# A six-block decoder layer pair: state space steps moved between the scores of the cross attention

## The chip, the cores and the metric

The kernel runs on one core of one Trainium2 chip. The metric is the time of one execution on the device in microseconds (us); lower is better. Before the change it is 467.51 us, the median of 3 runs (467.5 to 468.56).

A core has five engines, each with its own program in its own order: TensorE (PE in the rows; PEld is its weight load), VectorE (DVE), ScalarE (ACT), GpSimd (POOL) and SyncE (SP, which here only issues transfers). They meet by semaphores.

## The reference, cut to what matters

The input `x` is 4 x 256 x 128 (batch, position, feature). Six blocks add to it, each on its layer norm:

```python
x = x + mamba(norm(x))                     # a state space block
x = x + xattn(ctx, norm(x), mask)          # cross attention, 8 heads of 64
x = x + recurrent(norm(x))                 # a gated cell over the 4 batches
x = x + attn(norm(x))                      # causal attention with rotation, 16 heads of 8
x = x + autocorrelation(norm(x), ctx, ctx) # by Fourier transforms, top 5 delays
x = x + experts(norm(x))                   # 16 experts, 4 of them per row, and a shared one
```

The state space block projects each row to gates, values, B, C and step sizes, convolves over four positions, applies SiLU, forms `Y = (C B^T * decay) x` with `decay = exp(min(cum_i - cum_j, 0))`, multiplies with SiLU of the gates, normalises by the root of the mean square and projects back. In the cross attention the queries come from the rows of `x` ("latents", 256 per batch), keys and values from the context and the latents together (512 per batch). Queries and keys are divided by their lengths in each head, so each row needs the sum of squares of each head and a root:

```python
q, k = l2norm(q) * q_scale, l2norm(k) * k_scale
sim = einsum('bhid,bhjd->bhij', q, k) * 8;  out = softmax(sim) @ v
```

The experts compute `silu(x @ w_in) * (x @ v_in) * share`, where `share` is the row's routing weight for the expert (0 for all but four), and project with `w_out`.

## The kernel before, in words

Rows lie on the 128 partitions: eight tiles of 128 rows, two for each batch. Everything is in SBUF from the first stage on. PSUM has eight banks: four take turns for what ScalarE reads (`act_bank`), four for what VectorE reads (`vec_bank`); TensorE waits before it writes a bank until its last reader is done. Weights are loaded by SyncE early, and in later groups when a region is free.

The order of the work is written out by hand as three lists of steps, `ORDER` (line 310), `AORDER` (360) and `EORDER` (382). Each engine's program runs through the same list and issues its own part of each step, in this order; a step that is moved in the list moves in the queues of all engines. A name like `("head", 2, 5)` is a step, a kind (0: key row of the context, 1: key row of the latents, 2: query row) and a tile.

Steps of `ORDER`:
- `in` (two halves p, six chunks c): projection (TensorE, line 518); for the four convolved chunks a first tap on ScalarE (943), three more on VectorE (1199, 1201), then SiLU on ScalarE (935). `context`, `value`: transposes and value products (450).
- One batch of the state space block: `front` (transposes, C B^T and broadcasts of the running sums on TensorE, 548 to 560; scaled values, mask and differences on VectorE, 1217 to 1231; the Exp on ScalarE, 970), `decay` (1237), `back` (Y on TensorE, 567; gating on VectorE, 1243 to 1247; a square on ScalarE, 975), `out` (projection, 576 and 580; GpSimd's root, 1515; the residual on VectorE, 1255, statistics, 1108 to 1111, and GpSimd's root for two norms in one, 1519 to 1525), `rows2` (the normed rows, 1117), `latent` (their transposes).
- One row tile of the cross attention: `head` (product, 462; copy to one of two row buffers `hrows` by VectorE, 1159; square by ScalarE, 906), `sum` (sums of squares by head on VectorE, 1165, and the root on GpSimd, 1500), `norm` (for a query row, the scaling by its root, 1180), `turn` (four transposes, 473, and a copy by ScalarE). The roots of key rows are applied as the scale of the Exp.
- `sim` (scores of two heads, 600; eight Exp on ScalarE, 989), `den` (softmax sums, 612, and half of the product with the values, 483), `pv` (the other half), `result` (projection, 623, norm and residual), then for the recurrent cell `rows3`, `turn3`, `gates` (657, 660), `cell`.

In `ORDER` before, all twelve `in` come first, then the state space block of batches 0, 1, 2 and the front of 3 with the rows of batch 0 between, and then a loop over pairs of heads with lags (`sim` of heads h and h+1, `den` and `pv` of the four heads before), into which the rows of the next batch are set. At the end of the loop come the products of the autocorrelation that need only the context: `corr_rows` (492), `corr_vo` (638), `corr_spectra` (500), and then the last products of the recurrent cell (667, 668).

The attention after it (`AORDER`) first prepares all four batches: norm, transposes, queries and keys and their rotated twins (686), the rotation on VectorE (1341, 1344), a split of each into two halves of half precision (ScalarE copy 1026, GpSimd subtraction 1536), a spread into stripes of 32 rows (703) with copies on ScalarE and, with a bias, on VectorE (1348). Then come the scores; their row maxima (1361, 1362) are taken in a first pass of the scores of each batch.

`EORDER` sets the second half of the autocorrelation (`queries`, `spectra`, `delays`, `weights`, `mix`, `out5`) between the `up` steps of the experts: two products (836, 838), the SiLU (1079), the product with the gate (1462), then the routing weights spread over the rows by a product (843) and a second multiplication (1465). `choose` (1432 to 1450) finds the four experts of each row, `choice` transposes the weights (849), `down` projects (857).

## Time and profile before

| | us |
|---|---|
| median of 3 runs | 467.51 (467.5 to 468.56) |
| the profiled execution | 463.83 |
| its span, first to last instruction | 462.0 |
| TensorE busy | 377.5 (82%) |
| VectorE busy | 263.8 (57%) |
| ScalarE busy | 210.7 (46%) |
| GpSimd busy | 96.8 (21%) |
| mean granted TensorE clock | 0.934 of full |

Busy time is what an engine's instructions cover; an engine that waits in its program for a semaphore is idle. The chain of work that ended last is followed back from the last instruction, at each step to what released it; TensorE has 57% of it, VectorE 23%, GpSimd and ScalarE 6% each.

### The profile page before, as it was taken

The numbers are of one execution on the slowest core, as the hardware profiler recorded it, in microseconds if no ns is written. First come the engines' busy times: TensorE is split into PE (matmuls) and PEld (weight loads), VectorE is DVE, ScalarE is ACT, GpSimd is POOL, SyncE is SP. The second block draws the span as 40 slices with busy tenths as digits, with TensorE's granted clock in tenths as the row PEclk, the third lists the DMA queues.
The fourth block names the chain that finished last, engine by engine and source line by source line (L and its number), as shares of the span: only waits on it lengthen the run. The fifth ranks groups of instructions, "written<-read, shape, count | busy, mean of one in ns | idle before, by whom it ended". The sixth has DMA issues, their size and how long they took to land.

```text
span 462.0 us, 7572 instructions
## 1 busy us (share of the span) xinstructions
PE 377.5 (82%) x2866; PEld 233.2 (50%) x2866; DVE 263.8 (57%) x701; ACT 210.7 (46%) x399; POOL 96.8 (21%) x152
## 2 busy tenths in 40 slices
PE   0989658489799599789987958888988787998997
PEld 0645535355456356456647624245555464446437
DVE  2789977646273535532533166946864646775461
ACT  1598522358567285456523305236666332323220
POOL 3300335627146033400101033500000020010000
PEclk9999988799999799989999979859999976899999
DMA  8200000004000000000004000000000000000000
GB/s 300 95 0 0 2 1 1 0 1 138 0 1 1 0 2 1 2 0 3 1 1 154 1 1 1 0 1 1 3 0 4 0 2 0 1 1 3 20 1 23
DMA packets 4786, 8.90 MB, mean 19 GB/s; under 512 B 400, under 2 KB 3600, under 8 KB 4368
## 3 DMA queue, kind: packets, MB, share of 16 engines
q1 hardware_dynamic: 4752, 8.43, 5.3%
q8 instruction: 23, 0.38, 0.3%
q14 instruction: 11, 0.09, 0.1%
HBM read 7.90 MB, written 0.52 MB: 18 GB/s over the span
## 4 chain that ended last, share of the span: by engine, by line
PE 57%; DVE 23%; POOL 6%; ACT 6%; issue 4%; DMA 2%; SPq 0%; DVEq 0%; ACTq 0%
PE ps L600 5%; PE ps L483 4%; POOL rnk L1500 4%; PE ps L462 4%; PE ps L857 4%; PE ps L836 4%; PE ps L838 3%; DVE regA L1199 3%; PE ps L722 3%; PE ps L473 2%; PE ps L686 2%; PE ps L612 2%; PE ps L450 2%; DMA cx<-in_ctx 2%; ACT regA L1043 2%
## 5 line engine op out<-in xcount | busy, mean ns | idle before, releaser
L989 ACT ACTIVATE regA<-ps,shift,rnk 128x256 f32<-128x256 f32 x80 | 38.3, 575 | 9.1 <-PE ps L600 9.1
L1500 POOL TENSOR_TENSOR rnk<-ssq,half 128x8 f32<-128x8 f32 x24 | 40.5, 1689 | 2.0
L1485 POOL TENSOR_SCALAR rtmp<-mv 128x2 f32<-128x2 f32 x24 | 5.4, 227 | 145.6 <-DVE mv L1111 145.1
L1043 ACT ACTIVATE regA<-ps 128x768 f32<-128x768 f32 (+1 forms) x42 | 26.3, 657 | 16.7 <-PE ps L736 16.6
L473 PE MATMUL ps<-w_k,regB 128*128 128x128 f32 x96 | 17.2, 324 | 20.1 <-DVE regB L1180 19.5
L888 ACT ACTIVATE regA<-ps 128x256 f32<-128x256 f32 (+2 forms) x44 | 20.9, 500 | 27.4 <-PE ps L748 16.4
L1361 DVE TENSOR_REDUCE regA<-ps 128x2 f32<-128x512 f32 (+1 forms) x37 | 22.8, 615 | 14.1 <-PE ps L732 13.6
L1079 ACT ACTIVATE regA<-ps 128x512 f32<-128x512 f32 x18 | 10.7, 597 | 43.1 <-PE ps L836 43.1
L722 PE MATMUL ps<-regA 128*128 128x256 bf16 x128 | 23.0, 297 | 5.3 <-ACT regA L888 3.1
L473 PEld LDWEIGHTS ps<-w_k,regB 128*128 128x128 f32 x96 | 12.9, 165 | 27.0 <-DVE regB L1180 21.8
L1173 DVE TENSOR_TENSOR regA<-ps,regA 128x256 f32<-128x256 f32 x16 | 6.8, 425 | 31.7 <-PE ps L483 31.4
L989 ACT ACTIVATE regB<-ps,shift,rnk 128x256 f32<-128x256 f32 x48 | 23.4, 580 | 3.3 <-PE ps L600 3.3
L440 PE MATMUL ps<-w_k,urow 128*128 128x128 f32 x40 | 8.8, 348 | 17.6 <-DVE urow L1117 12.4
L888 ACT ACTIVATE regB<-ps 128x512 f32<-128x512 f32 (+1 forms) x25 | 11.8, 490 | 22.7 <-PE ps L690 10.7
L836 PE MATMUL ps<-uT,regB 128*128 128x512 f32 x36 | 21.3, 676 | 0.0
L1125 DVE TENSOR_TENSOR x<-x,ps 128x256 f32<-128x256 f32 x16 | 6.6, 410 | 25.5 <-PE ps L857 12.0
L1159 DVE COPY regB<-ps 128x512 f32<-128x512 f32 x24 | 16.3, 688 | 8.4 <-PE ps L462 8.4
L1499 POOL TENSOR_SCALAR ssq<-ssq 128x8 f32<-128x8 f32 x16 | 4.1, 253 | 75.7 <-DVE ssq L1165 74.9
L462 PE MATMUL ps<-w_x,uT 128*128 128x512 f32 x32 | 17.7, 678 | 2.4 <-DVE uT L1274 2.4
L1280 DVE RECIPROCAL regA<-ps 128x256 f32<-128x256 f32 x8 | 14.0, 1745 | 9.8 <-PE ps L612 9.8
L838 PE MATMUL ps<-uT,regB 128*128 128x512 f32 x36 | 19.4, 622 | 0.0
L857 PE MATMUL ps<-regB,regA 128*128 128x128 f32 x144 | 16.6, 276 | 2.9 <-DVE regA L1465 2.9
(284 smaller groups left out, 950.0 us busy)
## 6 DMA issues: line engine op xcount, KB each, us to landing
regB<-in_e SPq DMA_DIRECT2D x1, 1736.0 KB, 6.6
w_x<-in_xw SPq DMA_DIRECT2D x1, 1219.0 KB, 11.1
w_k<-in_k SPq DMA_DIRECT2D x1, 1157.0 KB, 6.5
regA<-in_h SPq DMA_DIRECT2D x1, 544.0 KB, 4.9
w_m<-in_m SPq DMA_DIRECT2D x1, 530.0 KB, 7.3
w_f<-in_f SPq DMA_DIRECT2D x1, 514.5 KB, 9.1
x<-in_x SPq DMA_DIRECT2D x1, 512.0 KB, 4.2
cx<-in_ctx SPq DMA_DIRECT2D x1, 512.0 KB, 8.6
```

The lines of the kernel that those rows point to most:

```text
L462: pe.matmul(t, (uT[0] if s else cnT)[:, tile // 2, tile % 2 * P:(tile % 2 + 1) * P], w, start=True, stop=True).then_inc(vec_full, 1)
L473: last = pe.transpose(t[:, c * P:(c + 1) * P], hrows[:, u % 2, c * P:(c + 1) * P], ident)
L600: last = pe.matmul(banks[r][:, kt % 2 * 256:(kt % 2 + 1) * 256], keys[rows, :], qT[rows, c, at:at + S], start=True, stop=True)
L722: pe.matmul(t[:, at:at + 2 * P].rearrange("p (m k) -> p m k", m=2), KB["ident"], KB[name].unsqueeze(1).broadcast_to([P, 2, P]), start=True ...
L836: pe.matmul(t, w1, uT[0][:, 2 * p:2 * p + 2, :], start=True, stop=True).then_inc(act_full, 1)
L838: pe.matmul(t, w3, uT[0][:, 2 * p:2 * p + 2, :], start=True, stop=True).then_inc(vec_full, 1)
L857: last = pe.matmul(t[:, hf * P:(hf + 1) * P], hid[:, k, at:at + P], G["w_out"][:, k * P:(k + 1) * P], start=(k == 0), stop=(k == HC - 1))
L888: act.activation(dst, src, ACT.Copy, scale=scale).then_inc(act_free, 1)
L989: last = act.activation(pT[n % XH][:, 2 * v + kt, :], scores[:, kt, :], ACT.Exp, bias=shift[:, 1:2], scale=rnk[:, v, 2 * b + kt, n % XH:n ...
L1043: act.activation(pT1[:, (b - 4) % 3, g:g + of.stop - of.start, :], scores[:, :, 0:3 * P], ACT.Exp, scale=1.0 / 11.3125)\
L1361: vec.tensor_reduce(mx[:, b, 1, i, heads], scores[:, :, 0:S], AX.X, ALU.max)
L1500: pool.tensor_tensor(rnk[:, s, tile, :], ssq[:, s, tile, :], half[:, 0:XH], ALU.pow).then_inc(rnk_ready, 1)
```

## The change

The lists are written anew, and steps are split so that their parts can stand apart:
- `sum` keeps VectorE's part; GpSimd's root is the step `root`. `front` loses its Exp to `grow`; `out` loses root, residual and statistics to `gain`; SiLU of the convolution is `silu`.
- Before the scores there are now only the first half of `in`, the state space block of batch 0 with the second half of `in` between its steps, batch 1 up to `back`, and the rows of batch 0, the query rows ahead of the latents' key rows. The block's batches 2 and 3, context tiles 2 and 3 and the last context values go into the loop over heads, in front of the score products' consumers (`FIRST`) or behind (`LAST`).
- Rows of the context are copied by ScalarE (after a square read from PSUM), not VectorE. Row buffers differ by kind: `hrows` for queries and late context rows, parts of `urow` for key rows of the first four tiles, `yg` and `ysq` for late latent rows. `yg` and `ysq` lie at new places.
- At the end of `ORDER` the gates come before `corr_vo`; the first half of the last recurrent products is opened in a step `open`; the second half of `corr_vo` and the spectra come behind the last recurrent products.
- The attention prepares batches 0 and 1 before the first scores, 2 and 3 between the scores. The first two subtractions are VectorE's, the bias copies of the second half ScalarE's. GpSimd's fills come before its roots of this norm, VectorE's weight casts before its residuals.
- The second multiplication of the experts is a step `weigh`, in place, later than `up`; `down` starts with the shared expert and waits for each expert's part singly.

```diff
-        for n, (p, c) in enumerate([(p, c) for p in range(2) for c in (2, 3, 4, 5, 0, 1)]):
-            ORDER.append(("in", p, c))
+        for n, c in enumerate((2, 3, 4, 5, 0, 1)):
+            ORDER.append(("in", 0, c))
...
+            if n >= 2:
+                ORDER.append(("silu", 0, n))
             ORDER.append(("context", n, 0) if n < B else ("value", 0, n - B))
...
+        ORDER += [("in", 1, 2)] + each("head", 0, 0) + [("front", 0, 0), ("in", 1, 3)] + each("turn", 0, 0) + [("grow", 0, 0), ("decay", 0, 0)]
+        ORDER += [("in", 1, 4), ("value", 0, 2), ("back", 0, 0), ("in", 1, 5), ("value", 0, 3), ("out", 0, 0)] + each("sum", 0, 0) + [("gain", 0, 0)]
+        ORDER += [("silu", 1, c) for c in (2, 3, 4, 5)] + [("in", 1, 0), ("value", 0, 4), ("in", 1, 1), ("value", 0, 5), ("front", 1, 0), ("grow", 1, 0)]
+        ORDER += [("rows2", 0, 0), ("latent", 0, 0)] + each("root", 0, 0) + each("head", 2, 0) + each("sum", 2, 0) + each("root", 2, 0)
+        ORDER += each("head", 1, 0) + [("decay", 1, 0)] + each("turn", 1, 0) + each("norm", 2, 0) + each("sum", 1, 0) + each("root", 1, 0)
+        ORDER += each("turn", 2, 0) + [("back", 1, 0)]
+
+        FIRST = {0: [("out", 1, 0), ("gain", 1, 0)], 2: [("latent", 1, 0)], 4: [("back", 2, 0)], 6: [("rows2", 2, 0)], 8: [("latent", 2, 0)],
+                 10: [("out", 3, 0), ("gain", 3, 0)], 16: [("latent", 3, 0)]}
+        LAST = {0: each("head", 0, 1), 1: [("rows2", 1, 0), ("front", 2, 0)] + each("value", 1, 0), 2: [("grow", 2, 0)] + each("turn", 0, 1) + each("sum", 0, 1),
+                3: each("head", 2, 1) + [("decay", 2, 0)] + each("sum", 2, 1) + each("root", 2, 1) + [("value", 0, 6), ("value", 0, 7)],
+                4: each("head", 1, 1) + each("norm", 2, 1), 5: [("out", 2, 0)] + each("turn", 1, 1) + [("gain", 2, 0)] + each("turn", 2, 1),
+                6: [("front", 3, 0)] + each("sum", 1, 1) + each("root", 0, 1) + each("root", 1, 1) + each("value", 1, 1),
...
-            t = vec_bank(("kr", u))
+            t = vec_bank(("kr", u)) if s else act_bank(("kr", u))
...
-                act.activation(squares[u % 2], hrows[:, u % 2, :], ACT.Square).then_inc(sq_ready, 1)
+                act.activation(squares[u % 2], row if s else pbank(for_act, ("kr", u)), ACT.Square).then_inc(sq_ready, 1)
+                if s == 0:
+                    act.activation(row, pbank(for_act, ("kr", u)), ACT.Copy).then_inc(act_free, 1)
...
-                    if h == 0:
-                        act.wait_ge(rnk_ready, max(UNIT[s, t] for s in range(2) for t in (2 * b, 2 * b + 1)) + 1)
                     for v in range(2):
+                        if h == 0:
+                            act.wait_ge(rnk_ready, max(ROOT[v, 2 * b], ROOT[v, 2 * b + 1]) + 1)
...
+        AORDER = [("scores", 0, 0), ("scores", 0, 1), ("turn4", 1, 0), ("scores", 1, 0), ("qk", 1, 0), ("scores", 1, 1), ("qk", 1, 1), ("lead", 1, 0)]
+        AORDER += [("scores", 2, 0), ("av", 2, 0), ("lead", 1, 1), ("scores", 2, 1), ("av", 3, 0), ("scores", 3, 0), ("st", 1, 0), ("scores", 3, 1), ("st", 1, 1)]
...
+            for b in range(2):
+                residual(("hrow", b), b)
+                var(4, b, x)
+            residual(("hrow", 2), 2)
+            rows(4, 0, x)
+            residual(("hrow", 3), 3)
+            rows(4, 1, x)
+            vec.wait_ge(r_in, 16)
+            turn_products(0, 0)
+            turn_sum(0, 0)
+            turn_products(0, 1)
+            rest(0)
+            turn_sum(0, 1)
+            var(4, 2, x)
+            rest(1)
+            var(4, 3, x)
...
+        EORDER = [("rows5", 1, 0), ("up", 0, 8), ("turn5", 1, 0), ("up", 0, 0), ("queries", 1, 0), ("up", 0, 1), ("choose", 0, 0), ("spectra", 1, 0)]
+        EORDER += [("up", 0, 2), ("delays", 1, 0), ("up", 0, 3), ("weights", 1, 0), ("up", 0, 4), ("choice", 0, 0), ("mix", 1, 0), ("up", 0, 5)]
+        EORDER += [("out5", 1, 0), ("up", 0, 6), ("weigh", 0, 0), ("rows6", 1, 0), ("up", 0, 7)] + [("weigh", 0, c) for c in (1, 2, 3)]
+        EORDER += [("turn6", 1, 0)] + [("weigh", 0, c) for c in (4, 5, 6, 7)] + [("logits", 1, 0), ("up", 1, 8), ("choose", 1, 0), ("down", 0, 0)]
+        EORDER += [("up", 1, 0), ("down", 0, 1), ("up", 1, 1), ("choice", 1, 0), ("up", 1, 2)]
+        EORDER += [step for c in range(3, 8) for step in (("weigh", 1, c - 3), ("up", 1, c))]
+        EORDER += [("weigh", 1, c) for c in (5, 6, 7)] + [("down", 1, 2), ("down", 1, 3)]
...
-                        for k in range(HC):
+                        for k in (8, *range(8)):
+                            vec_has(("cw", p, k) if k < 8 else ("vin", p, 8))
```

## Rows read from the trace of the kernel before

**Rows 1.** Windows: length, busy PE, PEld, DVE, ACT, POOL (instructions), PEclk, DMA, GB/s.

```profile
42.80:94.80 52.00, 35.15 (x202) 24.70 (x202) 41.00 (x95) 18.74 (x27) 22.53 (x33) 0.87 0.00 1
94.80:236.40 141.60, 123.81 (x1216) 76.51 (x1216) 67.12 (x144) 85.96 (x174) 42.07 (x59) 0.96 0.04 12
236.40:264.70 28.30, 24.05 (x158) 18.51 (x154) 7.92 (x25) 9.39 (x21) 1.87 (x4) 1.00 0.18 64
264.70:302.60 37.90, 27.23 (x126) 12.30 (x124) 28.54 (x69) 9.37 (x21) 14.99 (x18) 0.84 0.00 1
...
381.00:462.00 81.00, 71.10 (x304) 41.61 (x304) 44.44 (x134) 20.16 (x33) 2.80 (x6) 0.93 0.03 7
```

**Rows 2.** Chain of waits up to the first scores: start, length, what.

```profile
80.19 1.66 POOL rnk L1500
...
88.17 0.70 DVE regB L1180
...
92.91 1.82 PE ps L450 x4
...
94.74 1.93 PE ps L600 x16
```

**Rows 3.** Windows around three stops of TensorE in the loop of scores.

```profile
113.60:121.00 7.40, 4.10 (x34) 1.97 (x27) 3.44 (x6) 2.81 (x6) 4.04 (x4) 1.00 0.00 0
150.80:161.00 10.20, 5.33 (x18) 2.86 (x14) 5.83 (x14) 1.97 (x3) 0.93 (x2) 0.67 0.00 0
193.00:203.00 10.00, 5.12 (x25) 2.94 (x18) 6.17 (x15) 2.19 (x4) 0.93 (x2) 0.83 0.00 0
```

**Rows 4.** Chain of waits behind a stop, and from the recurrent step on.

```profile
155.78 1.97 PE ps L473 x8
...
157.75 3.24 PE ps L450 x4
...
251.44 1.79 PE ps L638 x16
...
255.82 5.15 PE ps L500 x12
...
260.97 0.43 PE ps L667 x2
...
272.13 5.97 PE ps L686 x8
...
281.05 3.70 PE ps L686 x8
...
450.95 8.32 PE ps L857 x72
```

**Rows 5.** Windows of one front, back and out (VectorE), front and out (TensorE).

```profile
79.00:82.82 3.82, 1.54 (x16) 1.21 (x16) 3.82 (x13) 0.81 (x2) 3.41 (x6) 1.00 0.01 2
83.90:85.52 1.62, 0.00 (x0) 0.00 (x0) 1.57 (x4) 0.43 (x1) 1.54 (x3) 1.00 0.00 0
74.30:76.64 2.34, 2.34 (x11) 1.30 (x11) 1.42 (x7) 0.00 (x0) 0.70 (x1) 1.00 0.00 0
75.95:78.62 2.67, 2.43 (x17) 1.83 (x15) 2.63 (x8) 0.04 (x1) 1.48 (x5) 1.00 0.01 3
...
102.10:103.90 1.80, 1.80 (x18) 1.76 (x17) 0.76 (x2) 1.26 (x2) 0.00 (x0) 1.00 0.00 0
```

**Rows 6.** Groups of instructions by line: count, busy us, mean ns, idle before.

```profile
L1159 DVE COPY regB<-ps 128x512 f32<-128x512 f32 x24 | 16.3, 688 | 8.4 <-PE ps L462 8.4
...
L1237 DVE TENSOR_TENSOR regA<-regA 128x1536 f32<-128x1536 f32 x4 | 7.0, 1752 | 0.4 <-ACT regA L970 0.4
```

**Rows 7.** Timeline of ScalarE around one table load.

```profile
402.39 1.28 ACT L1079 ACT_TABLE_LOAD   x1
403.68 0.60 ACT L1079 ACTIVATE regA<-ps 128x512 f32<-128x512 f32 x1
```

**Rows 8.** Timeline of TensorE in the expert stage: wait and releaser in brackets.

```profile
390.13 0.62 PE L849 MATMUL ps<-regA 128*48 128x128 bf16 x4 [2.68 <-DVE regA L1450]
```

More of the change, by code:

```diff
@@ L319, in each @@
             return [(step, s, 2 * b), (step, s, 2 * b + 1)]
-        ORDER += [("front", 0, 0)] + each("head", 0, 0) + [("decay", 0, 0), ("front", 1, 0)] + each("turn", 0, 0) + each("sum", 0, 0)
-        ORDER += [("back", 0, 0)] + each("head", 0, 1) + [("decay", 1, 0), ("out", 0, 0), ("front", 2, 0)] + each("turn", 0, 1)
-        ORDER += [("back", 1, 0), ("rows2", 0, 0), ("latent", 0, 0)] + each("sum", 0, 1) + each("head", 1, 0) + [("decay", 2, 0)]
-        ORDER += each("turn", 1, 0) + [("out", 1, 0)] + each("head", 2, 0) + each("sum", 1, 0) + [("front", 3, 0)] + each("sum", 2, 0)
@@ L343, in decoder @@
-            if b < 2:
-                ORDER += {6: each("head", 0, k + 1), 7: each("turn", 0, k + 1) + each("sum", 0, k + 1)}.get(h, [])
+            ORDER += LAST.get(n, [])
             if b >= 1:
@@ L492, in corr_rows, with corr_vo @@
                     last = pe.matmul(t[:, hf * P:(hf + 1) * P], src, C1["w" + name], start=True, stop=True)
+                last.then_inc(act_full, 1)
+            def corr_vo(bp):
+                t = act_bank(("vo", bp))
+                for i in range(2):
+                    for hf in range(2):
+                        at = (2 * i + hf) * P
+                        last = pe.matmul(t[:, at:at + P], vr[:, hf, 2 * bp + i, :], C1["wo"], start=True, stop=True)
                 last.then_inc(act_full, 1)
@@ L1207, in _ @@
                     own("cum")
-                elif kind == "head":
+                elif kind == "head" and b:
                     head_copy(b, c)
@@ L1317, in _ @@
                     vec.wait_ge(cell_ready, b + 2)
-            for b in range(B):
-                residual(("hrow", b), b)
-                var(4, b, x)
             vec.wait_ge(a_in, 16)
@@ new lines, in turn_sum, with rest @@
+            def turn_sum(p, k):
+                own(("qk", p, k, 1))
+                vec.tensor_tensor(rot[:, k, 0, :], rot[:, k, 0, :], rot[:, k, 1, :], ALU.add).then_inc(rope_ready, 1)
+            def rest(k):
+                vec.wait_ge(lead_ready, k + 1)
+                vec.tensor_tensor(qh[:, k, 1, 0:512], rot[:, k, 0, :], qh[:, k, 0, 0:512], ALU.subtract).then_inc(first_rest, 1)
+            for b in range(2):
+                residual(("hrow", b), b)
+                var(4, b, x)
+            residual(("hrow", 2), 2)
@@ new lines, in _ @@
+            rows(4, 0, x)
[10 more added lines that the diff above has]
+            var(4, 3, x)
+            for j in range(4):
+                full(("st", 0, 1, j))
+                vec.tensor_scalar(kst[:, j, 0:512], pbank(for_vec, ("st", 0, 1, j)), K["sixteen"], None, ALU.add).then_inc(vec_free, 1)
@@ L1510, in _ @@
             for kind, b, c in ORDER:
-                if kind == "sum":
+                if kind == "root":
                     head_root(b, c)
@@ L1546, in _ @@
             pool.sem_inc(gpad_set, 1)
+            for b in range(B):
+                norm_root(4, b)
             for kind, b, i in LORDER:
-                if kind == "out":
+                if kind == "lead":
+                    pool.wait_ge(lead_ready, 3 + i)
+                    pool.tensor_tensor(qh[:, i, 1, 512:1024], rot[:, i, 0, :], qh[:, i, 0, 512:1024], ALU.subtract).then_inc(rest_ready, 1)
+                elif kind == "out":
                     norm_root(5, b)
```

306 lines of the change are left out of this document (168 added, 138 removed).

## The prediction

> **What bounds the kernel now.** I read the busy time by stage first, then the chain of waits, then the timeline around each place where TensorE stops. In the stages [rows 1] the reader is to see that no engine bounds all of the span. From 42.8 to 94.8 us VectorE is busy 41.0 of 52.0 us and TensorE only 35.15: this is the state space block, and VectorE's queue sets its pace. From 94.8 to 236.4 us (cross attention) TensorE is busy 123.81 of 141.6 us. From 264.7 to 302.6 us (the opening of the second attention) VectorE has 28.54 of 37.9 us. In the expert stage, 381 to 462 us, TensorE has 71.10 of 81.0 us.
>
> The chain [rows 2] shows why the first scores start at 94.74 us only: a queue of roots on GpSimd (80.19 us and on; four stand in a row, at 1.7 to 2.0 us each), then the scaling of the query rows on VectorE (88.17), their transposes, the second half of batch 2's output step, two value products (92.91), and then the scores. The same pattern comes back before batches 1, 2 and 3: three windows [rows 3] hold 27.6 us in which TensorE is busy 14.55, so 13.05 of the 17.8 us that it idles between 94.8 and 236.4 lie there. After such a stop it runs at the lower of its two clocks (granted 0.67 in the second window): eight transposes take 1.97 and two value products (four pieces) 3.24 us [rows 4], where the latter cost 1.82 at full clock [rows 2].
>
> **The change, part by part.**
>
> *Before the first scores.* Batches 2 and 3 of the state space block, context tiles 2 and 3 and the last two context values move behind the first scores; K rows of the context are squared and copied by ScalarE. VectorE's queue ahead of the first scores loses: two fronts at 3.82, one back at 1.57, two outs with gain and statistics at 1.42 [rows 5], two decays at 1.75 and four row copies at 0.69 [rows 6], and two sums, not shown singly, estimated at the price of the copy, 0.69, since they read as many elements. That is, in this order, 7.6 + 1.6 + 2.8 + 3.5 + 2.8 + 1.4 = 19.7 us. The taps of the second half of the input projection stay ahead, but now stand between the steps of batch 0. VectorE's waits in this stretch (52.0 - 41.0 = 11 us) I keep, so the first scores come at 94.7 - 19.7 = 75.0 us. GpSimd doesn't bind: before the first scores it has 22.5 of 52 us now [rows 1] and loses two outs and two roots.
>
> New waits here: the tap of the last convolution chunk stands behind the square of batch 0's gated rows on ScalarE and so holds VectorE for about one square (0.6) and one tap, and the SiLU of the second half falls between two Exp steps: two more table loads, 1.28 us each by the load in [rows 7]. All lie on ScalarE, busy 18.74 of 52 us; hidden they cost 0, on the path about 4 us. I take 0 inside the waits kept above, and hold 4 for the range.
> The Trainium skill (ScalarE: Activation LUTs, "Rules for kernel authors" and "What ACT_TABLE_LOAD costs") speaks against this: group by table set, since a switch costs 2.66 us, load and drain. The trace shows the load, 402.39 to 403.67, and the next activation at 403.68 [rows 7], so no drain; by the page two switches on the path would add 5.3 and not 2.6 us, and the sum would be 2.7 us higher where they are on it.
>
> *The loop of scores.* TensorE's work in it grows by what moved: two outs at 1.80, two fronts at 2.43, one back at 1.54 [rows 5], two K rows (at the value products' 1.82, the same shape [rows 2]), their transposes (1.0, half of 1.97 at the lower clock [rows 4]), four values (twice 1.82 [rows 2]): 3.6 + 4.9 + 1.5 + 1.8 + 1.0 + 3.6 = 16.4 us. Its busy time becomes 123.8 + 16.4 - 2.4 (the half-clock excess of the two groups in [rows 4]) = 137.8. Idle: the 4.7 us outside the three windows stay. The stops should mostly go: a root is its own step now, queries get their roots and scaling ahead of the K rows, and every row has a buffer that no query waits for. I leave 3 of 13 us, since in the first eight heads two Mamba batches share the four banks and ScalarE. So 137.8 + 4.7 + 3 = 145.5, from 75.0 to 220.5, against 236.4: **-16 us**. ScalarE (85.96 us here now) gets about 13 more (two Exp of 1.5, squares, copies, values at 0.6, by the 0.60 in [rows 7]): 99 of 146 us, no bound. Bounds: if the stops all stay, -6; if all idle goes, -24. The five weight loads on SP wait for batch 3's statistics, which move into the loop; their first reader stands at its end, so nothing waits.
>
> *The tail of the recurrent step.* The projection of the values stood between the last transpose and the last gates (1.79); gates go first now, and about 1.3 is spared. The spectra (5.15) stood before the last product, while the cell needed about half of that: 2.6 spared. Four products of 0.43 are opened early: 1.7. One half of the projection (0.9) is put before the transposes [rows 4]. Sum -4.7.
>
> *The second attention's opening.* Only half of the batches is prepared before its first scores; the rest goes between scores, four bias steps go to ScalarE, two subtractions come to VectorE, and the weight casts run while VectorE waits. VectorE's 28.54 us [rows 1] become 28.5 - 0.7 - 2.8 + 1.4 = 26.4 (casts, bias steps and subtractions at the copy's 0.69 [rows 6]; the subtraction, whose halved output no row shows, might be 0.3 to 1.2, so the sum moves by 1). The first four products ran at the lower clock, 5.97 against 3.70 [rows 4], after TensorE had idled; now two spectra precede them. Waits were 9.4 us; I leave 7, for the start must still pass transposes, products, copy, subtraction, spread one behind the other. 33.4 against 37.9: -4.5. With the tail **-9 us**; bounds -4 (the queue gains nothing but the tail) and -14 (no waits). GpSimd's fills move ahead of its roots, into a stretch in which it is busy 1.87 of 28.3 us [rows 1]; were they late, the rows would start up to 2 us later.
>
> *Experts.* The products with the routing weights no longer stand right behind each up step, so the up steps need not wait for the routing: the stop of 2.68 us at 390.13 [rows 8] goes. VectorE's routing block, which made this stop, now stands before its products of the spectra, though, and may delay the step after them by as much as it delays TensorE now; I take 1 us; the instructions are as many as before. Of TensorE's 9.9 us of idle time [rows 1], some 2.7 lie behind its last product (450.95 and 8.32 on [rows 4], to 462.0). I take 2.7 - 1, and of the other 4.5 us and the half-clock excess there (about 4 by the ratio in [rows 4]) half, 4.3: **-6 us**; bounds +1 and -11.
>
> Sum: -16 - 9 - 6 = -31. The profiled execution took 463.83 us (span 462.0): 432.8. It was 3.7 us below the median of the timed runs, 467.51; on that footing the forecast is **436.5 us**.
>
> **Rivals.**
> (a) *The start doesn't come earlier by that much.* Batch 0 still runs front, decay, back, out, gain, rows, latent, query, root, scaling, transposes in a line, now with four chunks of taps and the second SiLU between. For it: every step but the taps is a handoff. Against: VectorE was full there, not waiting. With 8 us of the 19.7 lost and the stops half kept (3.5 more), it gives 448.
> (b) *All stops go and the clock stays up*: 8 more in the loop, 4 more in the two later stages: 424.
> (c) *Slower.* TensorE works in program order, and the loop now has, for batches 1 to 3, 27 steps of preparation and seven of the state space block, each able to hold the scores behind it. Before, a wrong place cost as in [rows 3]. From a mean of 31/34 = 0.9 us for each the whole gain is gone; at 1.2 us they cost 41 us, 10 more than the gain: 477. For it: the three stops are of this kind. Against: a root with its scaling takes about 5 us by [rows 2], and the steps stand one to three pairs of heads ahead of their use, each pair with 138/16 = 8.6 us of TensorE's work.
> (d) *Nothing comes of it*: the moved 16.4 us of TensorE work fill the loop while the first scores start only that much earlier: about 467, with the gains of the later stages lost too.
>
> **Numbers.** Forecast 0.55 (own range 428 to 444), (a) 0.20, (b) 0.12, (c) 0.09, (d) 0.04. The range of 8 in 10 leaves out (c), (d) and half of (b): 424 to 456. What a measurement here can tell from no change is about 0.3%. Faster: forecast, (a) and (b), 0.87; same 0.03; slower 0.10, with (c) and a part of (d).
>
> **What would show it.** Right: first scores at 71 to 79 us; the last scores' stage ending near 221; no idle of 3 us or more ahead of a batch's first scores; two table loads more on ScalarE before the first scores; VectorE's waits from the first residual of the recurrent step to the last row maximum at 7 us, not 9.4, and that stretch at some 33 us; TensorE without a stop of 2 us between the expert steps. Wrong: first scores after 85 us, TensorE under 90% busy in the loop with transposes or an out step waiting on VectorE, or ScalarE above 85% there.

## The result, and the profile after

The changed kernel takes 434.94 us (median; 433.95 to 435.4), the kernel before beside it 468.03 us; the ratio is 0.930, with a 95% interval of 0.926 to 0.933. So it is 33 us faster, and the forecast of 436.5 us was 1.6 us too high.

| mark (us from the span's start) | before | after | length of the stage that ends here: before, after | difference | forecast |
|---|---|---|---|---|---|
| first scores | 94.7 | 74.9 | 94.7, 74.9 | -19.8 | -19.7 |
| third batch's gates, the end of the loop of scores | 236.4 | 218.7 | 141.7, 143.8 | +2.1 (with the start: -17.7) | +3.8 (-16) |
| first residual of the recurrent step | 264.8 | 245.4 | 28.3, 26.7 | -1.6 | -4.7 |
| last row maximum of the second attention's opening | 302.3 | 279.2 | 37.6, 33.8 | -3.8 | -4.5 |
| first up step of the experts | 381.8 | 355.9 | 79.4, 76.7 | -2.7 | 0 |
| end of the span | 462.0 | 432.2 | 80.2, 76.3 | -3.9 | -6 |

The profiled execution after took 433.95 us, before 463.83. The sum of the stages is -29.8 us (lengths and differences are taken from unrounded marks); on the medians it is 33, because the profiled execution before lay 4.2 us below its median and the one after 1.0 below its own.

The windows by stage of the kernel after answer to [rows 1] (columns as there):

```profile
42.80:75.00 32.20, 23.51 (x104) 13.94 (x106) 22.50 (x45) 15.76 (x24) 15.29 (x20) 0.84 0.00 1
75.00:218.70 143.70, 135.12 (x1317) 85.72 (x1317) 81.81 (x182) 95.78 (x191) 51.89 (x73) 1.00 0.04 12
218.70:245.40 26.70, 20.67 (x142) 17.25 (x143) 9.79 (x29) 7.57 (x18) 8.31 (x10) 0.94 0.19 68
245.40:279.40 34.00, 29.93 (x137) 13.63 (x136) 26.17 (x64) 11.87 (x26) 6.51 (x10) 0.95 0.00 1
279.40:355.90 76.50, 64.50 (x776) 41.99 (x774) 45.49 (x153) 43.61 (x84) 4.67 (x10) 0.97 0.01 2
355.90:432.20 76.30, 67.90 (x301) 40.62 (x300) 42.74 (x134) 19.41 (x33) 2.80 (x6) 0.94 0.03 7
```

To be read in them: ahead of the first scores VectorE's busy time falls from 41.0 to 22.5 us, and the stage by 19.8. In the loop TensorE is busy 135.12 of 143.7 us and idles 8.6 (17.8 before); the forecast had 137.8 and 7.7. From 245.4 to 279.4 VectorE waits 7.8 us; the forecast left 7.

The last two stages before, between the same marks:

```profile
302.60:381.77 79.17, 67.75 (x773) 43.15 (x773) 45.34 (x153) 42.22 (x81) 4.67 (x10) 0.91 0.01 1
381.77:462.00 80.23, 70.33 (x301) 40.84 (x300) 44.44 (x134) 19.39 (x33) 2.80 (x6) 0.93 0.03 7
```

In the attention loop (the upper line) TensorE needs 3.2 us less after for about as many products (67.75 to 64.50), at a granted clock of 0.97 and not 0.91, and its idle time did not fall (11.4 to 12.0 us). In the expert stage (the lower line) it needs 2.4 us less for the same 301 products, and its idle time falls by 1.5 us.

The chain of waits up to the first scores after (start, length, what), which answers to [rows 2]:

```profile
65.18 1.65 POOL rnk L1603
...
70.58 0.70 DVE regB L1258
...
72.44 1.06 PE ps L602 x4
...
74.94 1.93 PE ps L635 x16
```

The chain has kept its form: root on GpSimd, scaling of the query rows on VectorE, then TensorE up to the scores (where the value products stood are now the products of batch 1's back step). It is the same chain with two roots in it and not four. Of the 19.8 us by which it ends earlier, 15.0 lie ahead of its first root, 2.6 in the roots and 2.2 behind them.

In the loop of scores the three stops of [rows 3] are gone. The longest idle times of TensorE between 100 and 218 us after are 1.49 and twice 1.38 us (timeline of TensorE; the idle time ahead of an instruction and what ended it in brackets):

```profile
117.62 1.13 PE L635 MATMUL ps<-regA 64*128 64x256 f32 x8 [1.49 <-ACT regB L965]
...
173.59 1.26 PE L499 MATMUL ps<-w_k,regB 128*128 128x128 f32 x8 [1.38 <-DVE regB L1258]
```

Before, two of its stops were these (same view, kernel before):

```profile
155.78 1.97 PE L473 MATMUL ps<-w_k,regB 128*128 128x128 f32 x8 [4.87 <-DVE regB L1180]
...
198.31 1.97 PE L473 MATMUL ps<-w_k,regB 128*128 128x128 f32 x8 [4.88 <-DVE regB L1180]
```

### The profile page after: what moved, and what is told of

It is laid out like the page before. It is cut to its first block, busy times and chain, and to the rows that moved or that the text cites. A ratio compares the mean times of both kernels' runs of the same rounds, so it can differ in the third digit from the quotient of the medians.

```text
span 432.2 us, 7572 instructions
## 1 busy us (share of the span) xinstructions
PE 368.3 (85%) x2866; PEld 229.3 (53%) x2866; DVE 256.8 (59%) x691; ACT 217.9 (50%) x413; POOL 97.3 (23%) x150
## 4 chain that ended last, share of the span: by engine, by line
PE 62%; DVE 19%; ACT 9%; POOL 3%; issue 3%; DMA 2%; SPq 0%; ACTq 0%; DVEq 0%
PE ps L635 5%; PE ps L509 5%; PE ps L908 4%; PE ps L484 4%; PE ps L647 3%; PE ps L888 3%; PE ps L890 3%; PE ps L768 2%; PE ps L553 2%; DMA cx<-in_ctx 2%; ACT regA L1110 2%; PE ps L658 2%; ACT regB L1061 2%; PE ps L472 2%; PE ps L689 2%
## 5 line engine op out<-in xcount | busy, mean ns | idle before, releaser
L1110 ACT ACTIVATE regA<-ps 128x768 f32<-128x768 f32 (+1 forms) x42 | 26.3, 657 | 14.9 <-PE ps L782 14.8
L768 PE MATMUL ps<-regA 128*128 128x256 bf16 x128 | 20.8, 275 | 5.9 <-ACT regA L939 3.2
L1190 DVE TENSOR_SCALAR urow<-x,mv,rstd 128x128 f32<-128x128 f32 x48 | 15.0, 397 | 12.0 <-POOL rstd L1628 6.3
L1563 DVE TENSOR_TENSOR regA<-regA,ps 128x512 f32<-128x512 f32 x18 | 12.4, 686 | 16.1 <-PE ps L890 15.8
L635 PE MATMUL ps<-regA 64*128 64x256 f32 x128 | 17.1, 384 | 2.2 <-ACT regB L965 1.5
L635 PE MATMUL ps<-regA,regB 64*128 64x256 f32 x128 | 18.1, 402 | 0.0
L908 PEld LDWEIGHTS ps<-regB,regA 128*128 128x128 f32 x144 | 16.7, 193 | 2.0 <-issue 1.3
L1198 DVE TENSOR_TENSOR x<-x,ps 128x256 f32<-128x256 f32 x16 | 6.6, 414 | 18.5 <-PE ps L908 9.5
L1589 POOL TENSOR_TENSOR rstd<-rtmp,half 128x2 f32<-128x2 f32 x24 | 17.1, 714 | 2.0
```

What stands on the lines that cost most here:

```text
L635: last = pe.matmul(banks[r][:, kt % 2 * 256:(kt % 2 + 1) * 256], keys[rows, :], qT[rows, c, at:at + S], start=True, stop=True)
L768: pe.matmul(t[:, at:at + 2 * P].rearrange("p (m k) -> p m k", m=2), KB["ident"], KB[name].unsqueeze(1).broadcast_to([P, 2, P]), start=True ...
L908: last = pe.matmul(t[:, hf * P:(hf + 1) * P], hid[:, k, at:at + P], G["w_out"][:, k * P:(k + 1) * P], start=(k == 8), stop=(k == 7))
L1110: act.activation(pT1[:, (b - 4) % 3, g:g + of.stop - of.start, :], scores[:, :, 0:3 * P], ACT.Exp, scale=1.0 / 11.3125)\
```

## The experiments

**What is the work of the state space block worth beside the scores?** Its steps from `front` to `gain` for batches 1 to 3 that the change moved behind the first scores are put ahead of them again; its rows for the attention (`rows2`, `latent`) stay where they are, and nothing else changes (the same steps are taken out of `FIRST` and `LAST`).

```diff
-        ORDER += each("turn", 2, 0) + [("back", 1, 0)]
...
+        ORDER += each("turn", 2, 0) + [("back", 1, 0), ("front", 2, 0), ("out", 1, 0), ("gain", 1, 0), ("grow", 2, 0), ("decay", 2, 0)]
+        ORDER += [("back", 2, 0), ("front", 3, 0), ("out", 2, 0), ("gain", 2, 0), ("grow", 3, 0), ("decay", 3, 0), ("back", 3, 0), ("out", 3, 0), ("gain", 3, 0)]
...
-        FIRST = {0: [("out", 1, 0), ("gain", 1, 0)], 2: [("latent", 1, 0)], 4: [("back", 2, 0)], 6: ...
+        FIRST = {2: [("latent", 1, 0)], 6: ...
```

> The changed kernel with all of the state space steps of batches 2 and 3 and the rest of batch 1 back ahead of the first scores: on VectorE three outs at 1.42, two fronts at 3.82, two backs at 1.57 and two decays at 1.75, 18.5 us; on TensorE 13 us leave the loop. Theory: VectorE's queue sets the first scores, which come at 90 to 93 in place of 74.9 us, and the loop gets shorter by 11 to 13 us, so 438 to 442 against 434.9. Rival: the start is set by waits, which the moved steps fill: first scores at 83 to 85 and the whole 431 to 434; or the loop keeps its length: 450 and more.

Measured: 452.47 us, ratio 0.9655 (0.962 to 0.969), 16.8 us slower than the changed kernel. (Each kernel was timed beside the kernel before anew; differences between kernels are those of the ratios, times 468 us.) The first scores come at 105.06 us, 30 later and not 18.5; the loop of scores is 11.8 us shorter, as expected. The expected total of 438 to 442 us was missed by that wrong start. The windows of this kernel (columns as in [rows 1]) and one of two like stops of TensorE:

```profile
75.00:105.00 30.00, 17.97 (x118) 15.30 (x114) 18.25 (x47) 4.85 (x5) 10.48 (x17) 0.73 0.00 1
105.00:237.00 132.00, 125.25 (x1206) 75.51 (x1206) 63.53 (x135) 90.99 (x186) 43.51 (x56) 0.98 0.04 13
```

```profile
84.75 1.13 PE L603 MATMUL ps<-regA,cx 128*64 128x256 f32 x4 [5.05 <-DVE regA L1316]
```

In the 30 us that came in, VectorE is busy 18.25, as the price list of [rows 5, 6] says, but no engine is full: each step of a batch is released by another engine, TensorE runs at a granted clock of 0.73 and twice waits 5 us. Ahead of the scores the steps cost their latency, 30 us; beside them they cost about 12 us of the loop, 9.9 of them TensorE's busy time (135.12 for 125.25). The rival that waits would absorb them is refuted. The order tried is not that of the kernel before, which kept the back and out steps of batch 3 behind its first scores and reached them at 94.7.

**What made the three stops?** First I took the distance as the cause: the preparation of batch 3 is pushed into the two pairs of heads ahead of its first scores.

```diff
-                14: each("head", 0, 3), 15: each("turn", 0, 3) + each("sum", 0, 3),
-                16: each("head", 2, 3), 17: each("sum", 2, 3) + each("root", 2, 3), 18: each("head", 1, 3) + each("norm", 2, 3),
-                19: each("turn", 2, 3) + each("turn", 1, 3) + each("sum", 1, 3), 20: each("root", 0, 3) + each("value", 1, 3), ...
+                20: each("head", 0, 3) + each("turn", 0, 3) + each("sum", 0, 3),
+                21: each("head", 2, 3) + each("sum", 2, 3) + each("root", 2, 3),
+                22: each("head", 1, 3) + each("norm", 2, 3) + each("turn", 2, 3) + each("turn", 1, 3), ...
```

> The changed kernel with the preparation of batch 3 of the cross attention (rows, roots, scaling, transposes) pushed into the last two pairs of heads ahead of its first scores. Theory of the stops: most of the gain in the loop is that these chains no longer end right ahead of a batch's first scores; pushed back, one stop of 4 to 8 us returns before the first scores of batch 3, by the 13.05 us over three stops of the kernel before: 439 to 443 against 434.9. Rival: VectorE, ScalarE and GpSimd have slack in the loop and nothing shows: 434 to 436.

Measured: 436.76 us, ratio 0.9337 (0.932 to 0.935). TensorE waits no longer at the query transposes than in the changed kernel, 1.38 us (timelines of TensorE, and of VectorE at the last normalisation of an output ahead of them):

```profile
185.60 1.26 PE L500 MATMUL ps<-w_k,regB 128*128 128x128 f32 x8 [1.38 <-DVE regB L1259]
```

```profile
169.37 0.73 DVE L1378 TENSOR_SCALAR regA<-ps,regA 128x128 f32<-128x128 f32 x2 [1.15 <-POOL regA L1590]
...
184.86 1.28 DVE L1259 TENSOR_TENSOR regB<-regB,rnk 128x512 f32<-128x512 f32 x2
```

The theory fell: no stop of 4 us came back. The time is 1.9 us higher by the ratios. In the profiled execution, the fastest of the seven, the first residual of the recurrent step comes 1.9 us later too (247.28 for 245.39), but 1.2 of that is the second group of the last gates at half clock (2.73 us for 1.55), and the stages behind it make it up (span 432.3 for 432.2). The loop itself is 0.7 us longer, so no more than that is shown to come from the place of batch 3.

The trace of the kernel before says more. VectorE, ahead of the stop that ends at 155.78, is held by the root of the statistics of batch 0's output, which stood on GpSimd behind the roots of two query tiles. Timelines of GpSimd and of VectorE, kernel before:

```profile
145.34 1.67 POOL L1500 TENSOR_TENSOR rnk<-ssq,half 128x8 f32<-128x8 f32 x1
...
147.30 1.67 POOL L1500 TENSOR_TENSOR rnk<-ssq,half 128x8 f32<-128x8 f32 x1
...
149.37 0.71 POOL L1486 TENSOR_TENSOR regA<-regA,half 128x2 f32<-128x2 f32 x1
```

```profile
150.11 0.73 DVE L1295 TENSOR_SCALAR regA<-ps,regA 128x128 f32<-128x128 f32 x2 [3.72 <-POOL regA L1486]
...
152.94 1.72 DVE L1280 RECIPROCAL regA<-ps 128x256 f32<-128x256 f32 x1
...
155.04 1.28 DVE L1180 TENSOR_TENSOR regB<-regB,rnk 128x512 f32<-128x512 f32 x2
```

From 146.4 to 155.0 VectorE waits 3.72 us and normalises that output, then takes a reciprocal of 1.72; the scaling of the query rows (line 1180), for which TensorE waits, is queued behind it all. The stop at 198.31 is alike. The first of the three, ahead of batch 1, is not: there the scaling itself waits up to 1.56 us for the queries' roots (TensorE 1.71 and 1.59 us), with no output ahead of it, and no run takes it apart. So for the stops of batches 2 and 3 two causes were left: the place of the roots on GpSimd (A), or the place of the queries behind the normalisation on VectorE (B). For A, the roots of batches 1 to 3 go back to their sums:

```diff
-                8: each("turn", 0, 2) + each("sum", 0, 2) + each("head", 2, 2), ...
+                8: each("turn", 0, 2) + each("sum", 0, 2) + each("root", 0, 2) + each("head", 2, 2), ...
...
-                10: each("head", 1, 2) + each("norm", 2, 2), 11: each("turn", 2, 2) + each("turn", 1, 2) + each("sum", 1, 2),
+                10: each("head", 1, 2) + each("norm", 2, 2), 11: each("turn", 2, 2) + each("turn", 1, 2) + each("sum", 1, 2) + each("root", 1, 2),
```

> The changed kernel with the roots of batches 1 to 3 back right behind their sums, as GpSimd had them, so that two key roots (2 us each) stand ahead of the root of each output's statistics. Theory A (the place of the roots made the stops): VectorE is held 2 to 4 us at the output's normalisation in place of 1.14, and TensorE stops again: 439 to 443 against 434.9. Theory B (the stops were there because the query rows stood behind that normalisation on VectorE; now they are turned before it): VectorE is held as long, but TensorE has nothing queued behind it: 434 to 436.5.

Measured: 435.48 us, ratio 0.930 (0.927 to 0.933), no change. VectorE is held longer at the output of batches 0 and 1 (2.25 and 1.70 us, 1.14 in the changed kernel), and TensorE's stops are the same. Timeline of VectorE in this kernel:

```profile
144.55 0.73 DVE L1377 TENSOR_SCALAR regA<-ps,regA 128x128 f32<-128x128 f32 x2 [2.25 <-POOL regA L1589]
```

For B, on top of that, the scaling and transposes of the queries of batches 2 and 3 go right behind the normalisation of an output (the cut shows batch 2):

```diff
-                10: each("head", 1, 2) + each("norm", 2, 2), 11: each("turn", 2, 2) + each("turn", 1, 2) + ...
-                12: [("rows2", 3, 0)] + each("value", 1, 2), ...
+                10: each("head", 1, 2), 11: each("turn", 1, 2) + ...
+                12: each("norm", 2, 2) + each("turn", 2, 2) + [("rows2", 3, 0)] + each("value", 1, 2), ...
```

> The roots of batches 1 to 3 behind their sums as in the earlier try (which moved the time by nothing), and for batches 2 and 3 also the scaling of the query rows and their transposes put behind the step that normalises the output of the batch two before, as the kernel before had them on VectorE. Theory B (the stops came from query rows queued behind that normalisation): two stops of 3 to 5 us come back at the query transposes, with half clock behind them: 441 to 446 against 434.9. Rival (separate row buffers or the earlier start made them go): 435 to 437.

Measured: 444.34 us, ratio 0.950 (0.946 to 0.954), 9.5 us slower. Both stops are back. Timelines of TensorE and VectorE in this kernel:

```profile
148.31 1.97 PE L499 MATMUL ps<-w_k,regB 128*128 128x128 f32 x8 [4.44 <-DVE regB L1258]
...
190.61 1.72 PE L499 MATMUL ps<-w_k,regB 128*128 128x128 f32 x8 [3.54 <-DVE regB L1258]
```

```profile
142.65 0.73 DVE L1377 TENSOR_SCALAR regA<-ps,regA 128x128 f32<-128x128 f32 x2 [3.47 <-POOL regA L1589]
...
147.58 1.28 DVE L1258 TENSOR_TENSOR regB<-regB,rnk 128x512 f32<-128x512 f32 x2
```

The stops are of 4.44 and 3.54 us, and behind the first the transposes take 1.97 us, the half clock of [rows 4]. So "queries prepared first" is the part that removes these two stops; roots as steps of their own add nothing that was measured once the queries are ahead. That standing right behind the output is what counts, another run suggests: with batch 3 pushed back (above) its query rows were scaled behind one too, but 14.8 us after its normalisation (169.37 and 0.73, then 184.86), and TensorE waited 1.38 us. Separate row buffers allow that order; without them it wasn't tried.

**Why did the recurrent step give 1.6 us and not 4.7?** The timelines of GpSimd, VectorE and TensorE after:

```profile
232.47 1.80 POOL L1633 MEMSET regA<- 128x2048 f16 x1
```

```profile
232.55 1.87 DVE L1190 TENSOR_SCALAR urow<-x,mv,rstd 128x128 f32<-128x128 f32 x2 [1.14 <-POOL rstd L1589]
```

```profile
234.47 0.44 PE L679 MATMUL ps<-w_k,urow 128*128 128x128 f32 x2 [4.36 <-DVE urow L1190]
...
235.43 2.93 PE L689 MATMUL ps<-uT,w_f 128*128 128x256 f32 x6 [0.52 <-DVE uT L1395]
```

The first fill, moved ahead, starts 0.08 us before VectorE's two normalisations; these take 1.87 us where two took 0.60 elsewhere (248.06 in the same trace), and TensorE waits for them. Then the first products of the last gates run at half clock for a part. In the experiment the fills wait until those rows are written.

```diff
+            pool.wait_ge(ln_rows, 4 * 3 + B)
             after(pool.memset(mneg, 0.0))
```

> The changed kernel with GpSimd's three fills (1.80 us each, from 232.47 us) held back until VectorE has written the last normalised rows of the recurrent step. Theory: the first fill slows VectorE's two normalisations from 0.60 to 1.87 us, on the path; without it -1.3 us, and a further -1.5 if the shorter stop of TensorE (3.1 in place of 4.4 us) leaves its clock up: 432 to 434 against 434.9. Rival: the 1.87 us come from something else (the same rows, the same 1.87), or the fills then collide with the gate arithmetic and delay the second attention's roots: 435 to 436.

Measured: 431.9 us, ratio 0.924 (0.922 to 0.927), some 2.6 us better than the change; the size is uncertain by about 2 us, since two intervals meet in it. In the profiled execution the rows take 0.60 us, the stop is 3.09:

```profile
233.59 0.60 DVE L1190 TENSOR_SCALAR urow<-x,mv,rstd 128x128 f32<-128x128 f32 x2 [1.14 <-POOL rstd L1589]
```

```profile
234.25 0.44 PE L679 MATMUL ps<-w_k,urow 128*128 128x128 f32 x2 [3.09 <-DVE urow L1190]
...
235.21 2.04 PE L689 MATMUL ps<-uT,w_f 128*128 128x256 f32 x6 [0.52 <-DVE uT L1395]
...
237.05 2.70 PE L692 MATMUL ps<-regA 128*128 128x256 f32 x6
```

The clock stayed low for a part of the gates in this execution too (2.04 and 2.70 us for two groups of six). So the stage is only 1.0 us shorter in it (219.67 to 245.44), and the 1.7 us by which its span is shorter lie behind the residual, where nothing was changed (the experts take 75.1 us for 76.3): the fill's hold of 1.27 us is shown, the rest of the 2.6 is not shown to be its work. To see what this is worth, the stop is filled with products that write the same result again, with the fills held back as before:

```diff
                     last = pe.matmul(t[:, hf * P:(hf + 1) * P], src, C1["w" + name], start=True, stop=True)
+                if name == "v" and b == B - 1:
+                    for again in range(12):
+                        hf = again % 2
+                        last = pe.matmul(t[:, hf * P:(hf + 1) * P], cT[:, b, hf * P:(hf + 1) * P], C1["wv"], start=True, stop=True)
```

> The changed kernel with the fills held back as before, and with the last pair of value projections of the correlation repeated six times, 12 products that write the same result again, into TensorE's stop ahead of the last transposes of the recurrent step. Theory: the stop drops TensorE to half its clock, so that the first three products of the last gates take 2.93 in place of 1.5 us; kept busy it keeps the clock: 1 to 1.5 us less than with the fills held back alone (431.9): 430.4 to 431. Rival: the clock falls for another reason, or the repeats push the transposes back: 432 to 433.

Measured: 432.54 us, ratio 0.924 (0.921 to 0.927): nothing won against the fills held back alone. In the profiled execution the theory's local part holds, the gates take 1.56 and 1.46 us. But so they do, with the stop unfilled, in the kernel of the second try for the experts (below), whose instructions up to there are those of the fills held back alone. Both, in this order:

```profile
236.16 1.56 PE L693 MATMUL ps<-uT,w_f 128*128 128x256 f32 x6 [0.52 <-DVE uT L1399]
...
237.56 1.46 PE L696 MATMUL ps<-regA 128*128 128x256 f32 x6
```

```profile
233.50 0.44 PE L679 MATMUL ps<-w_k,urow 128*128 128x128 f32 x2 [3.10 <-DVE urow L1190]
...
234.46 1.56 PE L689 MATMUL ps<-uT,w_f 128*128 128x256 f32 x6 [0.52 <-DVE uT L1395]
...
235.86 1.46 PE L692 MATMUL ps<-regA 128*128 128x256 f32 x6
```

A stop of 3.1 us ahead of these gates was followed by half clock in one execution and by full clock in another. That the clock was worth 1.4 to 1.7 us in this place (4.11 us for the gates in the changed kernel and 4.38 with the fills held back, against 2.69 at full clock) is shown for single executions; that a filled stop shortens the median is not.

**The experts.** The changed kernel has a new stop of TensorE, which the forecast priced at 1 us. Timeline of TensorE after:

```profile
371.24 1.01 PE L855 MATMUL ps<-w_k,w_m 128*128 128x256 f32 x2 [3.88 <-DVE w_m L1501]
...
379.72 0.71 PE L864 MATMUL ps<-w_k,w_f 128*128 128x128 f32 x4 [1.06 <-DVE w_f L1526]
```

VectorE's first routing block (364.56 to 368.6) stands ahead of the products of the spectra, for which TensorE waits. The first try puts it behind them and one up step:

```diff
-        EORDER = [..., ("up", 0, 1), ("choose", 0, 0), ("spectra", 1, 0)]
-        EORDER += [("up", 0, 2), ("delays", 1, 0), ...
+        EORDER = [..., ("up", 0, 1), ("spectra", 1, 0)]
+        EORDER += [("up", 0, 2), ("choose", 0, 0), ("delays", 1, 0), ...
```

> The changed kernel with VectorE's first routing block (some 4 us) moved from ahead of the spectra's products of the second pair to behind them and behind one up step. Theory: TensorE's stop of 3.88 us at 371.24 goes, the block runs in VectorE's wait of 3.15 us at 374.85, and all behind it comes 3 to 4 us earlier: 431 to 432 against 434.9. Rival: the stop only changes its place (the weighing steps then wait for the block, or the last weighings of VectorE, 4.27 us, set the end): 434 to 435.

Measured: 434.27 us, ratio 0.928 (0.926 to 0.930), not to be told from the change. The rival was right; the stop moved:

```profile
369.19 0.67 PE L855 MATMUL ps<-w_k,w_m 128*128 128x256 f32 x2 [1.05 <-DVE w_m L1501]
...
378.37 0.71 PE L864 MATMUL ps<-w_k,w_f 128*128 128x128 f32 x4 [3.45 <-DVE w_f L1526]
```

The second try, with the fills held back, puts the block behind the weights of the correlation:

```diff
-        EORDER += [("up", 0, 2), ("delays", 1, 0), ("up", 0, 3), ("weights", 1, 0), ("up", 0, 4), ("choice", 0, 0), ("mix", 1, 0), ("up", 0, 5)]
-        EORDER += [("out5", 1, 0), ("up", 0, 6), ("weigh", 0, 0), ("rows6", 1, 0), ("up", 0, 7)] + [("weigh", 0, c) for c in (1, 2, 3)]
+        EORDER += [("up", 0, 2), ("delays", 1, 0), ("up", 0, 3), ("weights", 1, 0), ("choose", 0, 0), ("up", 0, 4), ("mix", 1, 0), ("up", 0, 5)]
+        EORDER += [("out5", 1, 0), ("up", 0, 6), ("choice", 0, 0), ("rows6", 1, 0), ("up", 0, 7)] + [("weigh", 0, c) for c in (0, 1, 2, 3)]
```

> The changed kernel with the fills held back and the first routing block behind VectorE's correlation weights, its transposes two up steps later. In the earlier try the stop moved from the delays (3.88 to 1.05) to the mixing step (1.06 to 3.45), since the block stood ahead of the weights. Theory: behind them it delays neither, both stops fall to about 1 us, and the end comes 2.5 to 3.5 us earlier than with the fills held back alone (431.9): 428.5 to 429.5. Rival: VectorE's work up to the last weighing is the bound, whatever its order: 431.5 to 432.5.

Measured: 430.6 us, ratio 0.922 (0.919 to 0.926): the best of all, though not to be told from the fills held back alone (0.924). The stops are down to 1.05 and 1.47 us, 2.4 less than in the change:

```profile
365.89 0.67 PE L855 MATMUL ps<-w_k,w_m 128*128 128x256 f32 x2 [1.05 <-DVE w_m L1501]
...
372.77 0.71 PE L864 MATMUL ps<-w_k,w_f 128*128 128x128 f32 x4 [1.47 <-DVE w_f L1526]
...
390.38 5.30 PE L908 MATMUL ps<-regB,regA 128*128 128x128 f32 x36
```

The stage shortened by only 1.3 us (353.4 to 428.4, against 355.9 to 432.2). About 1 us came back as clock: the first 36 products of the first pair's projection took 5.30 us, in the changed kernel 4.25. With the fills held back alone the stage took 75.1 us, as long as here, so these executions show no gain from the routing block's place.

What is the expert part worth by itself? It is put into the kernel before, first without the new order inside the projection, then with it:

```diff
-                    vec_has(("cw", p, 7))
...
-                        for k in range(HC):
+                        for k in (8, *range(8)):
+                            vec_has(("cw", p, k) if k < 8 else ("vin", p, 8))
```

> The kernel before with the expert part of the change alone (order of the last steps, routing weights multiplied in by steps of their own). Theory from the stage's length after the change (80.2 to 76.3 us): -4 us, 464 against 468. My forecast had -6: 462. Rival: the saving only holds with the clock that the changed opening leaves, then -1 to -2.

Measured: 467.41 us, ratio 0.9995 (0.998 to 1.002): nothing.

> The kernel before with the expert part of the change, now with the last projection too: it takes the shared expert's chunk first and waits for each weighed chunk by itself, where the earlier try (467.4, no change) kept one wait for the last chunk. Theory: the saving of the stage is that edit, the stop of 1.8 us and the half clock (9.9 for 8.3 us) ahead of the last projection: 463.5 to 465 against 468. Rival: the saving needs the changed opening: 467 to 468.

Measured: 464.87 us, ratio 0.994 (0.992 to 0.996): 2.8 us. The last projection in the two kernels (timeline of TensorE):

```profile
450.16 9.93 PE L859 MATMUL ps<-regB,regA 128*128 128x128 f32 x72 [1.82 <-DVE regA L1467]
```

```profile
455.04 8.31 PE L859 MATMUL ps<-regB,regA 128*128 128x128 f32 x72
```

With one wait for the last weighed chunk TensorE stops 1.82 us and runs a part at half clock, 9.93 for 8.31 us: 3.4 us together. The stage takes 81.1 us in the first and 77.5 us in the second kernel (80.2 before, 76.3 after). So with one wait the late weights gained nothing, and with the projection that takes the chunks as they come 2.8 us, as the theory had it. What that projection would give with the weights in their old place was not tried, and it may be as much: the kernel before waits ahead of both its projections, the changed kernel ahead of neither. Timeline of TensorE before:

```profile
421.47 8.30 PE L857 MATMUL ps<-regB,regA 128*128 128x128 f32 x72 [1.68 <-DVE regA L1465]
...
450.95 8.30 PE L857 MATMUL ps<-regB,regA 128*128 128x128 f32 x72 [1.25 <-DVE regA L1465]
```

**Table loads.** A SiLU and an Exp of four columns go ahead of each convolution tap of the second half:

```diff
+                    if b == 1:
+                        act.activation(junk[:, 8 * k:8 * k + MH], M["a_log"], ACT.Silu)
+                        act.activation(junk[:, 8 * k + MH:8 * k + 2 * MH], M["a_log"], ACT.Exp)
                     vec_bank_full(key)
```

> The changed kernel with a SiLU and an Exp of four columns ahead of each of the four convolution taps of the second half: eight function table loads more on ScalarE before the first scores. My forecast took such loads as hidden. Theory: ScalarE is busy 15.8 of 32.2 us there but each tap stands between TensorE's product and VectorE's taps, so part shows: at 1.28 us a load and 0.2 for each activation, 8 x 1.5 = 12 us fully on the path, and half of it hidden, +6: 441. Rival 1, all hidden: 435. Rival 2, each switch costs 2.66 us, load and drain, 8 x 2.9 = 23 us and most of it on the path: 450 and more; then the activation behind a load starts late in the trace.

Measured: 439.44 us, ratio 0.940 (0.936 to 0.944), 4.7 us slower. Twelve loads now stand before the first scores, six in the changed kernel; the scores come at 80.21 us, 5.3 later. One pair on ScalarE:

```profile
36.70 1.28 ACT L1017 ACT_TABLE_LOAD   x1
37.99 0.20 ACT L1017 ACTIVATE junk<-w_m 128x4 f32<-128x4 f32 x1
38.20 1.28 ACT L1018 ACT_TABLE_LOAD   x1
```

Six loads more (two of the eight fell together with others) at 1.29 us and eight activations at 0.20 are 9.3 us on ScalarE, of which 5.3 show. A load starts 0.01 us after the activation in front of it, and the activation behind it 0.01 us after it. The Trainium skill (ScalarE: Activation LUTs, "What ACT_TABLE_LOAD costs") has 1.28 us for the load and 1.38 us of drain for each switch: the load agrees, the drain shows in none of these rows.

## Why the prediction was right, step by step

- *The total* is nearer than its terms. Against the forecast the stages missed by -0.1, -1.7, +3.1, +0.7, -2.7 and +2.1 us, and these cancel to 1.4: the attention loop, for which nothing was forecast, pays for the tail and the experts. That is luck.
- *Before the first scores*, 19.7 us off VectorE's queue, waits kept: 74.94 for 75.0, by two parts that were each a little off: VectorE's busy time fell by 18.5 us (41.00 to 22.50), and its waits by 1.3 (11.0 to 9.7). The price list by instructions was right as a difference. That it was VectorE's queue alone is not: put ahead again, the steps cost 30 us, 12 of them waits, which is the mechanism of rival (a). The prediction's "VectorE was full there, not waiting" is too strong even for the kernel before (busy 41.0 of 52.0 us), and two roots on GpSimd left the chain, for which the sum had no term.
- *The two more table loads, 0 within a bound of 4*: six loads stand there after, four before. The marks leave nothing for them, but the experiment shows that such loads are hidden only in part where they stand ahead of a tap (5.3 of 9.3 us show). Of the changed kernel's loads from there on, one stands ahead of a tap (39.47, the tap at 42.16), two behind the last tap (50.54 and 56.16, the tap at 49.19).
- *The loop, -16*: -17.7. TensorE's busy time was 2.7 us under the forecast (135.1 for 137.8), its idle time 0.9 us over. The reason that I gave for the stops named three things at once (root steps, queries first, buffers); the runs show the queries' place on VectorE as the decisive one for two of the three.
- *The tail of the recurrent step, -4.7*: it gave -1.6. This is the term that was mis-sized. The sum was made of products alone, and these came nearly as forecast: with the fills held back and the clock up, in the second try for the experts, the stage takes 24.1 us (218.90 to 243.01), 4.2 less than before. But the move of GpSimd's fills was costed at nothing but a possible delay of the rows by "up to 2 us" from GpSimd's own queue. In place of that a fill held VectorE 1.27 us, and half clock took 1.4 more (4.11 us for the gates, 2.69 in that try). Together 2.7 of the 3.1 us that were missing.
- *The opening, -4.5*: -3.8, with waits of 7.8 for 7 us. No run takes this part by itself.
- *Attention loop, 0*: -2.7, with the same steps. All of it is TensorE's busy time (3.2 us less, at a granted clock of 0.97 and not 0.91); what kept the clock up no run shows.
- *Experts, -6*: -3.9. The stop of 2.68 us did go, but a stop of 3.88 came where the prediction put 1 us (1.05 is left there when the routing block is moved on, so 2.8 is the block's). What the stage gained came from elsewhere: the stops of 1.68 and 1.25 us ahead of the two projections, which the prediction had only in "the other 4.5 us", and 2.4 us of TensorE's busy time for the same 301 products, which no run takes apart. Its sign "TensorE without a stop of 2 us between the expert steps" failed.
- Rival (c), slower by 34 steps that hold TensorE: not so; but one such step in the wrong place, the queries behind a normalisation, costs 4 to 5 us for each batch (9.5 us for two), so its mechanism exists.

## What to carry to other kernels

When a step is moved, look at each in-order queue that it passes and ask what it now stands behind: two of the three stops here came from a short step (a scaling of 1.28 us) queued right behind a chain through another engine. Work made of short steps on several engines costs its latency alone and little more than its TensorE time beside a long loop: 30 us ahead of the scores against 12 beside them here. A stop taken away at one place is a gain only when nothing later in the same chain waits for the same engine; check the next wait behind it before counting it.

## What the runs showed of the hardware that I had not expected

- A fill on GpSimd (128 x 2048, f16, 1.80 us) held VectorE's normalisation from SBUF to SBUF: 1.87 for 0.60 us, ending 0.15 us after the fill. With the fill later it took 0.60 us in three kernels. A copy from PSUM beside the next fill (VectorE, 234.95) took 0.42 us, as in the kernel before with no fill beside it (251.47). The Trainium skill (SBUF — State Buffer, "SBUF: two separate sides") describes a pair of ports that GpSimd shares with VectorE's instructions of a two-port mode, and that one of them holds for a whole instruction while the other waits. The row agrees with that; in which mode the normalisation ran, no row shows.
- TensorE's clock fell behind a stop in one execution and stayed up in another with the same instructions (3.09 and 3.10 us of stop). Of the six runs of the kernel with the fills held back, the spans go with the mean granted clock: 429.6 us at 0.972, 433.1 us at 0.953. The spread between runs of one kernel goes with the clock.
- A switch of the function table cost ScalarE 1.29 us in the rows shown, and nothing more.
